# Series steps of the power chain in four VectorE instructions, and powers read with their index innermost

## The edit

A Taylor step took six instructions: four of the complex product (two of 128x192, two of 128x96), one that divides by k and one that adds 1. Now 1/k is the scalar of the two products and 1 is added in the real part's subtraction: four instructions. `twice` wrote t+2 in two instructions and then took the product; now t+2 is formed inside the first product: four in place of six. In `raised` the storage of the powers was and is with the index innermost in memory and reversed (`zq` 14, `zp` 15 float32 in a row); the instructions went over the 96 channels innermost, a step of one row, and now go over the c powers innermost, a step of one element downwards, with the channels outside. The scratch `sr`, `si` is laid out the same way. Numbers of instructions and of elements in `raised` are unchanged.

```diff
-        sr, si, cl = pieces_of(free[2], ((2, KA // 2, DH),) * 2 + ((2, D),))
+        sr, si, cl = pieces_of(free[2], ((2, KA // 2 * DH),) * 2 + ((2, D),))
@@ taylor(k)
-                cmul(p, v, p)
-                step(nc.vector.tensor_scalar(p, p, 1.0 / k, None, ALU.mult))
-                step(nc.vector.tensor_scalar(p[:, 0], p[:, 0], 1.0, None, ALU.add))
+                nc.vector.scalar_tensor_tensor(out=q[:, 0:2], in0=v[:, 0:1].to_broadcast([128, 2, DH]), scalar=1.0 / k, in1=p,
+                                               op0=ALU.mult, op1=ALU.mult)
+                step(nc.vector.scalar_tensor_tensor(out=q[:, 2:4], in0=v[:, 1:2].to_broadcast([128, 2, DH]), scalar=1.0 / k,
+                                                    in1=p, op0=ALU.mult, op1=ALU.mult))
+                nc.vector.scalar_tensor_tensor(out=p[:, 0], in0=q[:, 0], scalar=1.0, in1=q[:, 3],
+                                               op0=ALU.add, op1=ALU.subtract)
+                tt(p[:, 1], q[:, 1], q[:, 2], ALU.add)
@@ twice(o, t)
-                nc.vector.tensor_scalar(p[:, 0], t[:, 0], 2.0, None, ALU.add)
-                step(nc.vector.tensor_copy(p[:, 1], t[:, 1]))
-                cmul(o, t, p)
+                nc.vector.scalar_tensor_tensor(out=q[:, 0:2], in0=t[:, 0:1].to_broadcast([128, 2, DH]), scalar=2.0, in1=t,
+                                               op0=ALU.add, op1=ALU.mult)
+                tt(q[:, 2:4], t[:, 1:2].to_broadcast([128, 2, DH]), t, ALU.mult)
+                nc.vector.tensor_tensor(o[:, 0], q[:, 0], q[:, 3], ALU.subtract)
+                tt(o[:, 1], q[:, 1], q[:, 2], ALU.add)
@@ raised(z, new, e, low, c)
-                shape = [128, 2, c, DH]
-                nc.vector.tensor_tensor(sr[:, :, 0:c], e[:, 0:1].unsqueeze(2).to_broadcast(shape), z[:, :, low:low + c], ALU.mult)
-                tt(si[:, :, 0:c], e[:, 1:2].unsqueeze(2).to_broadcast(shape), z[:, :, low:low + c], ALU.mult)
-                nc.vector.tensor_tensor(z[:, 0, new:new + c], sr[:, 0, 0:c], si[:, 1, 0:c], ALU.subtract)
-                tt(z[:, 1, new:new + c], sr[:, 1, 0:c], si[:, 0, 0:c], ALU.add)
+                shape = [128, 2, DH, c]
+                old = z[:, :, low:low + c].rearrange("p k c d -> p k d c")
+                made = z[:, :, new:new + c].rearrange("p k c d -> p k d c")
+                re, im = (x[:, :, 0:DH * c].rearrange("p k (d c) -> p k d c", c=c) for x in (sr, si))
+                nc.vector.tensor_tensor(re, e[:, 0:1].unsqueeze(3).to_broadcast(shape), old, ALU.mult)
+                tt(im, e[:, 1:2].unsqueeze(3).to_broadcast(shape), old, ALU.mult)
+                nc.vector.tensor_tensor(made[:, 0], re[:, 0], im[:, 1], ALU.subtract)
+                tt(made[:, 1], re[:, 1], im[:, 0], ALU.add)
```

## The computation

```python
dA = delta[:, None] * (A_re + 1j * A_im)
A_bar = jnp.exp(dA)
B_bar = (A_bar - 1.0) / A * B_mat
vand = jnp.exp(dA[:, :, None] * ell[None, None, :])      # powers of A_bar
coef = C_mat * B_bar
K = jnp.einsum('dn,dnl->dl', coef, vand)                 # the taps
y = jnp.fft.ifft(uf * Kf[None, :, :], axis=-1)[..., :seq_len].real
```

## Baseline

| | before |
|---|---|
| time, median of 3 | 1130.31 us |
| the profiled execution's own time | 1131.53 us |
| its span | 1129.5 us |
| PE / DVE / ACT / POOL busy | 91% / 79% / 49% / 56% |
| 20 to 40 us: PE / DVE busy, DMA share | 17.65 / 18.96 us, 0.66 |
| 60 to 80 us | 14.22 / 19.66 us, 0.91 |
| 80 to 120 us | 32.17 / 38.88 us, 0.68 |
| 120 to 160 us | 38.19 / 30.19 us, 0.71 |
| folds on the chain that ended last begin at | 18.56, 31.85, 41.20, 51.45, 63.04, 80.04, 91.87, 103.89, 119.90 us |

### One profiled run, no edit

The page is one execution under the profiler, slowest core; times in us unless marked ns, Lnnn a source line. Parts: engine busy times, 40 slices in busy tenths (PEclk is TensorE's granted clock), DMA queues, the critical chain, the costliest instruction groups (busy, mean ns, idle before and its releaser), DMA issues.

```text
span 1129.5 us, 24252 instructions
## 1 busy us (share of the span) xinstructions
PE 1022.7 (91%) x7867; PEld 715.8 (63%) x7868; DVE 890.9 (79%) x2663; ACT 557.7 (49%) x1047; POOL 630.2 (56%) x637
## 2 busy tenths in 40 slices
PE   5969899599499999999999999899999999989884
PEld 4968788589366666666666666556666656656452
DVE  6999967567688888988888886678888888866885
ACT  1134534357655565565555555246565656543231
POOL 0134521200367777777777786237777777773453
PEclk9999999789699999999999999999999999999898
DMA  9596687866422323332222233747676767616896
GB/s 330 201 306 214 203 284 238 194 173 164 122 72 65 117 69 118 115 96 88 73 82 68 70 105 118 217 96 156 146 163 139 160 146 165 148 66 219 293 316 212
DMA packets 192772, 178.64 MB, mean 158 GB/s; under 512 B 127050, under 2 KB 156942, under 8 KB 192650
## 3 DMA queue, kind: packets, MB, share of 16 engines
q1 hardware_dynamic: 158402, 127.47, 41.3%
q0 software_dynamic: 19488, 39.17, 9.9%
q10 hardware_dynamic: 14760, 10.46, 2.9%
HBM read 90.78 MB, written 66.93 MB: 140 GB/s over the span
## 4 chain that ended last, share of the span: by engine, by line
PE 44%; POOL 19%; DVE 16%; issue 15%; DMA 3%; ACT 1%; SPq 1%; POOLq 0%; ACTq 0%; DVEq 0%
POOL routed L1378 13%; PE u_out L1747 7%; PE ps L514 6%; PE u_gate L1731 5%; PE u_short L1731 5%; PE u_up L1731 5%; PE conv L816 4%; DMA end_part<-parts 3%; DVE u L538 2%; POOL rs L1354 2%; DVE sums L644 2%; PE psg L1212 2%; PE conv L820 2%; PE pso L1227 2%; PE psu L1212 2%
## 5 line engine op out<-in xcount | busy, mean ns | idle before, releaser
L1807 POOL DMA_INDIRECT parts<-unit_yu,unit_token x208 | 204.6, 984 | 89.7 <-issue 49.4
L1378 POOL DMA_INDIRECT routed<-rows_w,slot x198 | 215.1, 1086 | 64.6 <-issue 64.3
L514 PE MATMUL ps<-w,sums 128*98 128x192 f32 x768 | 148.0, 338 | 5.2 <-DVE sums L644 5.2
L1559 DVE SCALAR_TENSOR_TENSOR hf<-psu,sg 128x512 f32<-128x512 f32 x120 | 82.8, 690 | 66.2 <-PE psu L1212 42.5
L1299 ACT ACTIVATE sg<-psg 128x512 f32<-128x512 f32 x120 | 71.9, 599 | 126.8 <-PE psg L1212 126.7
L1227 PE MATMUL pso<-ffn_w_hi,hh 128*128 128x192 f16 x480 | 119.0, 248 | 13.0 <-DVE hl L1564 9.9
L514 PEld LDWEIGHTS ps<-w,sums 128*98 128x98 f32 x768 | 121.9, 170 | 13.3 <-DVE sums L644 5.5
L445 POOL TENSOR_TENSOR e_rs<-e_ve,mhalf 98x8 f32<-98x8 f32 x16 | 50.5, 3154 | 140.0 <-DVE e_ve L681 133.2
L1227 PE MATMUL pso<-ffn_w_hi,hl 128*128 128x192 f16 x480 | 119.0, 248 | 0.0
L1227 PE MATMUL pso<-ffn_w_lo,hh 128*128 128x192 f16 x480 | 118.9, 248 | 0.0
L1212 PE MATMUL psg<-xt,ffn_w_hi 128*128 128x512 f16 x360 | 118.2, 383 | 0.0
(11 more groups left out here) (236 smaller groups left out, 2768.9 us busy)
## 6 DMA issues: line engine op xcount, KB each, us to landing
sums<-in_xa_dram SPq DMA_DIRECT2D x48, 392.0 KB, 5.5
sums<-in_xb_dram SPq DMA_DIRECT2D x48, 392.0 KB, 6.9
end_part<-parts SPq DMA_DIRECT2D x48, 384.0 KB, 5.1
resid<-sums ACTq DMA_DIRECT2D x32, 294.0 KB
hin<-resid SPq DMA_DIRECT2D x48, 192.0 KB, 3.8
out_dram<-end_part SPq DMA_DIRECT2D x48, 192.0 KB, 3.6
stage<-in_w_all_dram SPq DMA_DIRECT2D x8, 576.0 KB, 4.2
routed<-stage SPq DMA_DIRECT2D x11, 392.0 KB, 5.7
```

The source lines that it names most:

```text
L514: nc.tensor.matmul(out, xa[(C * g + c) % NSLOT][:, t], w32[:, c], start=(plain and c == 0 and k == 0), stop=False, skip_group_check=True)
L1378: nc.gpsimd.indirect_dma_start(out=routed[:, :], out_offset=bass.IndirectOffsetOnAxis(ap=slot[q][:, k, t:t + 1], axis=0), in_=rows_w[q][:, ...
L1559: nc.vector.scalar_tensor_tensor(out=hf[i][:], in0=psu[:, i], scalar=1.0 / SCALE, in1=sg[i][:], op0=ALU.mult, op1=ALU.mult).then_inc(s["hf ...
L1807: nc.gpsimd.indirect_dma_start(out=parts[:, :], out_offset=bass.IndirectOffsetOnAxis(ap=token[r][:, k:k + 1], axis=0), in_=y[r][:, k, :], ...
```

## A guess before measuring

VectorE sets the pace up to group 8's fold, TensorE after it. 6.1 us from the series plus 4.2 to 7.6 us from the powers gave 10.3 to 13.7; 11 us was taken off: 1119.5 us, range 1115.5 to 1124.5.

## Measured

Run time went down by 1.4%.

The changed kernel takes 1115.89 us (median of 4 runs, 1115.23 to 1116.43) against 1130.38 us (1129.49 to 1131.78). The ratio is 0.9864 with a 95% interval of 0.984 to 0.9888, which is 15.4 us of 1130.3 (12.7 to 18.1); the two medians differ by 14.5 us.

A forecast was written before the change was run, and what follows sets the result against it.

The forecast's parts named there:

- if everything counted: Whole kernel: the case in which all the predicted VectorE savings reach the end, giving 1116 us.
- nearly one for one: Ahead of group 8's fold: removed VectorE time should move the end almost equally, as long as TensorE still has gaps there.
- the second term: Raising steps: the new order takes back half to nine tenths of about 8.5 us strided excess, 4.2 to 7.6 us.
- short runs lie between strided and contiguous: Raising steps: runs of 2 to 7 neighbours that straddle 16-byte SBUF lines would run between strided and contiguous rates.
- 40 ns more for each fused instruction: Taylor and doubling steps: fused forms may cost some 40 ns more than plain ones, leaving about 6.1 of 6.9 us.
- The first term: Six Taylor steps and ten doublings lose two instructions each, 6.9 us in all, about 6.1 us after fusing costs.
- waits for pixels: A little VectorE time may turn into these waits, since DMA share was 0.91 from 60 to 80 us; 11 us taken off.
- The way to a slower kernel: Raising steps, 25 us: if each short or downward run costs extra they take twice as long, about 1149 us; slower 0.06.
- gaps to give: Up to 120 us: TensorE waits 15.9 us in five places for a group's last fold; the gain needs such gaps.

## Review

### Why the prediction was right in its mechanism and too small in its sum

The change made the kernel 14.5 us faster by the medians and 15.4 us by the ratio, because about 15 us of VectorE work left the stretch (up to the fold of group 8, 119 us into the run) in which VectorE alone sets the pace. That fold began at 105.16 us in place of 119.02, and VectorE's last work before the convolution at 206.2 us in place of 220.1: 13.9 us at both. The prediction said 11 us and 1119.5 us, with 1116 us if everything counted, and a range from 1115.5 us; by the ratio the changed kernel stands at 1114.9 us. It added up two terms, 6.1 us for instructions that leave the series and 4.2 to 7.6 us for strided instructions that become contiguous.

- The prediction let VectorE set the pace up to group 8 and counted its time nearly one for one, and that was right. 9.2 us of VectorE work added at groups 5 and 6 of the changed kernel moved that fold by 9.0 us and the kernel by 10.1 us; 9.4 us added at groups 12 and 13 cost nothing that can be seen (0.8 us by ratio, within the noise).
- The step that failed is the size of the second term: the prediction took half to nine tenths of the excess of the strided instructions, 4.2 to 7.6 us of 8.5, because it supposed that short runs lie between strided and contiguous. All of it came back, 8.4 us by the rows: the 128x1344 product went from 2491 to 1557 ns, and with the order changed alone the kernel was 8.8 us faster (5.5 to 12.1). In a kernel of VectorE instructions alone, runs of 7 in rows of 15 took 1558 ns and packed elements 1559 ns; even runs of 2 took 567 against 558 ns.
- The prediction allowed 40 ns more for each fused instruction, 0.8 us in all, and no row showed such a cost. There is none: they took 351 to 357 ns, and the plain product of the same size 366 ns.
- The first term was right otherwise: 6.9 us of removed series instructions moved the fold of group 8 by 6.1 us when they were removed alone. The kernel was then 5.2 us faster (3.2 to 7.3), and the end of the embedding 3.4 us earlier; TensorE, after waiting 4.9 us for that fold, ran part of the next 12 us at half clock (granted clock 0.61 from 112 to 124 us), which fits the difference.
- The prediction took some of the gain off for waits for pixels. A loss of about that size came, 1.4 us of 15.3 ahead of group 8's fold, but not for that reason: 0.5 us of it went at the first fold to a longer wait for the projection's constants, and the rest in small pieces of 0.1 to 0.3 us a step. That the allowance fitted is luck.
- The way to a slower kernel that the prediction named, a cost of each short or downward run, doesn't exist here: reversed reads took 1558 ns, as forward ones did, and no raising instruction became more than 6 ns slower.
- TensorE still had gaps to give, as the prediction required: it waited 21.1 us for VectorE up to group 8 before and 8.1 us after. (The prediction counted 15.9 us and left out the 5.2 us for group 8's own fold.) With each raising step cut to one copy, the fold of group 8 came another 13.9 us earlier, but the gain stopped at about 8 us more, where those gaps were used up.

What stays open is the 1 us or so by which the timed gain exceeds 13.9 us. It lies within the interval (12.7 to 18.1 us), and the identical code behind the embedding took between 906.0 and 911.7 us in the profiles.

### What to carry to other kernels

Let a VectorE instruction over float32 go innermost along the dimension that is contiguous in memory, even if only two elements lie together there: runs of 2 or 7 ran at the packed rate, while single elements at a step of 4 or more cost 0.64 to 0.76 ns each on top of 1.04. Before costing such a change, compare the slope of the slow rows with that of contiguous rows, and count the whole difference. Slack of an engine has to be looked up for each stage: the same 9 us of VectorE work cost about 10, 9 and 0 us at groups 5, 8 and 12. A lump that makes TensorE run dry can cost more than the wait: with the work at groups 8 and 9, 4.6 us of waiting were followed by a stretch at half clock, and the end of the embedding came 6.0 us later. And pixel buffers three groups deep left no room to fold two groups ahead of TensorE: with every fold one group earlier VectorE waited 33.2 us for pixels after 118 us, and not 17.6, and the kernel was some 18 us slower (waits for other rows had a part in it that was not taken apart). Carry an early gain to the end of the next stage before counting it: with the fold of group 8 put ahead of the statistics and some clearing of tiles put behind the last normalisations, 6.0 us at the start of the convolution were 3.8 us at its end.

### What the runs showed of the hardware

- A float32 stream at step 2 ran at full rate (1558 ns for 1344 elements), at step 3 took 1958 ns, and from step 4 on 2420 to 2578 ns, the wider steps (2435 ns at 15) a little less than the narrow ones (2544 ns at 4).
- The penalty of a strided read and of a strided write do not add: 2435 ns read, 2439 ns written, 2442 ns both.
- TensorE's clock doesn't answer each wait alike: after 2.0 us of waiting with the order changed alone it stayed at full speed, and after 2.1 us in the changed kernel a stretch at half speed followed (0.86 in 100 to 112 us). After 5.2 us in the kernel before less clock was lost (0.91 in 112 to 124 us) than after 4.9 us with the series alone (0.61). From group 8's fold to the end of the embedding it took 99.3 us with the order alone and 99.4 us with the extra work at groups 12 and 13, both at full clock there, against 101.0 us before and after the change and 103.7 us with the series alone.
